# In the state loop of a decoder kernel, the decay's zeros are written by GpSimd instead of VectorE

## The chip, the cores and the metric

The kernel runs on 1 core of one Trainium2 chip. The metric is the device time of one execution in microseconds (us). Engine names in the profile: PE is TensorE's matmul, PEld its weight load, DVE VectorE, ACT ScalarE, POOL GpSimd, SP SyncE (here the engine that issues most DMAs). A name with a q, such as DVEq or SPq, is the instruction queue in front of that engine.

## The reference, cut to what matters

Two decoder layers, each attention, cross-attention and feed-forward with a residual and a layer norm after each. The change touches only the first one, a selective state-space layer over B = 8 sequences of L = 100 steps, D = 512 channels and N = 16 states:

```python
A   = -jnp.exp(A_log)                          # (D, N)
A_d = jnp.exp(A * delta[..., None])            # the decay
B_d = (A_d - 1.0) / A * Bm[:, :, None, :]      # the input's factor
def step(h, inputs):                           # scanned over the 100 steps
    h = Ad_t * h + Bd_t * x_t[..., None]       # h starts at zero
    y = jnp.einsum('bdn,bn->bd', h, C_t)
```

The kernel runs all 8 sequences of a channel as one scan over T = 800 columns. So that a sequence does not carry its state into the next, the decay is set to zero at the first step of each: 8 columns, 100 apart.

## The kernel before, in words

Channels lie on the 128 partitions in KD = 4 groups. One **round** of the state loop handles one group of channels and one state: 64 rounds, unrolled. `AD`, `U`, `W`, `HS` and `V` each hold 2 buffers of 128x800 f32, taken by turns, so `AD[:, i % 2]` is the decay of round i. In a round:

- ScalarE writes the decay with an Exp (L1239), once the scan of two rounds ago has read that buffer (`ad_free`). Between these it evacuates key and value banks of PSUM (L1223, L1224, L1229).
- VectorE, for round i, in this order: the input product U of round i+1 (`scaled_input`, L1649), eight zeros into AD of round i (L1655), the scan of round i (L1658), the weighted input W of round i+1 (`weighted_input`, L1714), the output V of round i (`output`, L1665), and the low parts of 0, 1 or 2 keys (`keys_low`, L1676). `summed` (L1684) comes once in mid-loop, and at the end.
- TensorE adds V into four PSUM banks with an identity matmul (L768), and between rounds makes the next layer's keys (L745) and values (L749): 96 such products in 64 rounds. VectorE's scan of round i waits on `v_used`, that TensorE has read V of round i-2.
- SyncE stores keys (L548, four DMAs per key) and values (L551), loads the rows B and C (L535), and now and then a sequence of the context (L510). Key slots are three: ScalarE's L1223 waits until the stores of the key three before have landed.
- GpSimd issues two loads of the last layer's weights (L1501) and then waits in `unit_pool` for `wt_full` (L1505), which VectorE signals only after the loop (L1780). In between it has no work.

The semaphores around the change: `w_done` is raised once before the loop by 2 and then by 1 with every W, so `w_done >= i + 3` says that W of round i is written, and with it that AD of round i has been read by the product. `rz` is raised by the zeros and waited for by the scan. There are two branches, chosen by the data of A; in the one run here (`v.Else()`), W of round i+1 is made right behind the scan of round i. GpSimd's instructions are the same for both branches.

```python
for i in range(ROUNDS):
    if i + 1 < ROUNDS:
        scaled_input(i + 1)
    run_scan(i)
    if i + 1 < ROUNDS:
        weighted_input(i + 1)
    if i == 2 * N:
        summed(0)
    output(i)
    keys_low(i)
```

Of the kernel before, what the change touches and what calls it, by code (L numbers as in the profile page):

```python
# [16 lines left out]
B, L, D = 8, 100, 512  # L17
T = B * L
# [44 lines left out]
def program(nc, xT, vecs, small16, bcb, alog, ident_d, ones_d, rope_d, perm_d, mask_d, wiT, wrT, selT, bcT, dwT,  # L63
# [3 lines left out]
    with ctx:  # L67
# [3 lines left out]
        def sem(name):  # L71
            return ctx.enter_context(nc.semaphore(name))
# [22 lines left out]
        def at(off, *dims, rows=P, dt=F32):  # L95

            n = math.prod(dims)
            assert off + n <= (SPLIT_WORDS if dt == F32R else ARENA_WORDS), (off, n)
            v = (ARENA if dt == F32 else SPLIT)[0:rows, off:off + n]
            if len(dims) == 2:  # L100
                return v.rearrange("p (a b) -> p a b", a=dims[0])
            if len(dims) == 3:
                return v.rearrange("p (a b c) -> p a b c", a=dims[0], b=dims[1])
            return v
# [51 lines left out]
        AD, U, W, HS = (at(12800 + 2 * T * j, 2, T) for j in range(4))  # L156
# [37 lines left out]
        u_ready, w_done = sem("input_ready"), sem("input_read")  # L194
        rz, v_ready, v_used = sem("restart_set"), sem("output_ready"), sem("output_summed")
# [6 lines left out]
        NKV, ROUNDS, AHEAD, LATE = 2 * KD + SJ, N * KD, 10, 6  # L202
# [78 lines left out]
        def batches(eng, turn):  # L281

            turn(0, None, 0)
            with eng.Fori(0, B // 2 - 1) as two:
                turn(two * 2 + 1, two * 2, 1)
                turn(two * 2 + 2, two * 2 + 1, 0)
            turn(B - 1, B - 2, 1)
            turn(None, B - 1, 0)
# [75 lines left out]
        def units(b, prev, e):  # L364

            n, first = (4, FIRST_UNITS + 3 * B) if b is None else (3, b * 3 + FIRST_UNITS)
            return [(first + i, (FIRST_UNITS + e + i) % 2) for i in range(n)]
# [21 lines left out]
        def batches3(eng, turn):  # L389

            turn(0, None, None, 0)
            turn(1, 0, None, 1)
            with eng.Fori(0, B // 2 - 1) as two:
                turn(two * 2 + 2, two * 2 + 1, two * 2, 0)
                turn(two * 2 + 3, two * 2 + 2, two * 2 + 1, 1)
            turn(None, B - 1, B - 2, 0)
            turn(None, None, B - 1, 1)
# [80 lines left out]
        def tiles(eng, turn):  # L478

            turn(0, None, None, None, NU, 1)
            turn(1, 0, None, None, NU + 1, 0)
            turn(2, 1, 0, None, NU + 2, 1)
            with eng.Fori(0, (NT - 5) // 2) as two:
                turn(two * 2 + 3, two * 2 + 2, two * 2 + 1, two * 2, two * 8 + (NU + 6), 0)
                turn(two * 2 + 4, two * 2 + 3, two * 2 + 2, two * 2 + 1, two * 8 + (NU + 10), 1)
            turn(NT - 2, NT - 3, NT - 4, NT - 5, 4 * NT + NU - 14, 0)
            turn(NT - 1, NT - 2, NT - 3, NT - 4, 4 * NT + NU - 10, 1)
            turn(None, NT - 1, NT - 2, NT - 3, 4 * NT + NU - 6, 0)  # L490
            turn(None, None, NT - 1, NT - 2, 4 * NT + NU - 3, 1)
            turn(None, None, None, NT - 1, 4 * NT + NU, 0)
# [1002 lines left out]
        @block.gpsimd  # L1495
        def _(pool):
            pool.memset(eps_c[:, :], LN_EPS)
            pool.memset(ZERO, 0.0).then_inc(zero_ready, 1)

            def load_unit(u, slot):  # L1500
                pool.dma_start(RAW[slot], wf[:, bass.ds(u * D, D)]).then_inc(s_raw[slot], 16)  # L1501

            def unit_pool(u, us):

                pool.wait_ge(wt_full, u + 1)  # L1505
                pool.sem_inc(unit_seen, 1)
                pool.dma_start(wt_dram[:, bass.ds(u * D, D)], WTS[us]).then_inc(s_wst[us], 16)
                if not isinstance(u, int) or u + 2 < NU:
                    load_unit(u + 2, us)

            for us in range(2):
                load_unit(us, us)
            for u in range(FIRST_UNITS):
                unit_pool(u, u % 2)

            def qk_pool(b, prev, e):
                for u, us in units(b, prev, e):
                    unit_pool(u, us)

            batches(pool, qk_pool)  # L1520
            pool.wait_ge(rt_dve, 3)
            pool.wait_ge(xb_high, B)
            pool.wait_ge(s_zero, 16)
            for i in range(2):
                for b in range(B):
                    pool.indirect_dma_start(x_slots, bass.IndirectOffsetOnAxis(POSI[0:L, i * B + b:i * B + b + 1], 0), XTOK[b],
                                            None).then_inc(s_scat, 16)
            for e in range(2):
                pool.wait_ge(s_y[e], 16 + 16 * (NBLK // 2))
            pool.wait_ge(ck_low, NBLK * CHUNKS + FM)  # L1530
            for b in range(B):
                if b >= 4:
                    pool.wait_ge(xb_low, NBLK + b - 3)
                for i in range(2):
                    pool.indirect_dma_start(G[b % 4][i], None, y_slots,
                                            bass.IndirectOffsetOnAxis(POSI[0:L, i * B + b:i * B + b + 1], 0)).then_inc(s_g[b % 4], 16)
            pool.wait_ge(rot, 6)

            def attn1_pool(b, prev, old, e):

                if b is not None:
                    pool.wait_ge(sc_read, b + 1)
                    pool.tensor_copy(QB[e], QR[:, :, bass.ds(b * L, L)]).then_inc(qkb, 1)
                    pool.tensor_copy(KB[e], KR[:, :, bass.ds(b * L, L)]).then_inc(qkb, 1)

            batches3(pool, attn1_pool)
            pool.wait_ge(ln_out, 8)
            for e in range(2):
                for i in range(2):
                    pool.memset(PX[e][i][:, S:SJ * P], 0.0).then_inc(pad_ready, 1)  # L1550
            pool.memset(QZ[0].bitcast(F32), 0.0).then_inc(pad_ready, 1)
            pool.wait_ge(s_qst, stored_before + 128)
            pool.memset(QZ[1].bitcast(F32), 0.0).then_inc(pad_ready, 1)
            pool.wait_ge(ln_out, 9)

            def ffn_pool(a, g, d, l, piece, e):
                if a is not None:
                    if isinstance(a, int) and a == 2:
                        pool.wait_ge(ln_out, 10)
                    if g is not None:  # L1560
                        pool.wait_ge(xk_full, g + 1)
                    if isinstance(a, int) and a == NT - 1:

                        pool.memset(XB[1 - e][:, :, T - a * P:P], 0.0).then_inc(pad_ready, 1)
                        pool.wait_ge(pad_ready, 7)
                        pool.tensor_copy(XB[1 - e][:, :, 0:T - a * P], XT[:, :, a * P:T]).then_inc(xb_ready, 1)
                    else:
                        pool.tensor_copy(XB[1 - e], XT[:, :, bass.ds(a * P, P)]).then_inc(xb_ready, 1)

            tiles(pool, ffn_pool)  # L1570

        @block.vector
        def _(v):
# [77 lines left out]
            def run_scan(i):  # L1651

                r = i % 2
                v.wait_ge(w_done, i + 3)
                v.memset(AD[:, r, 0:T:L], 0.0).then_inc(rz, 1)  # L1655
                v.wait_ge(v_used, i + 1)
                v.wait_ge(rz, i + 1)
                v.tensor_tensor_scan(HS[:, r, :], AD[:, r, :], W[:, r, :], 0.0, ALU.mult, ALU.add).then_inc(ad_free, 1)  # L1658
# [29 lines left out]
            with v.If(any_tiny > 0):  # L1688
                softplus_end()
                for i in range(ROUNDS):  # L1690
                    c, n, w = place(i)
                    r = i % 2
# [15 lines left out]
            with v.Else():  # L1708
                def weighted_input(i):

                    r = i % 2
                    v.wait_ge(ad_ready, i + 1)
                    v.wait_ge(u_ready, i + 1)
                    v.scalar_tensor_tensor(W[:, r, :], AD[:, r, :], -1.0, U[:, r, :], ALU.add, ALU.mult).then_inc(w_done, 1)  # L1714

                softplus_end()
                scaled_input(0)
                weighted_input(0)
# [10 lines that stand above are left out]
# [508 lines left out]
```

## Time and profile before

| what | value |
|---|---|
| median of 3 runs | 2242.78 us (2239.03 to 2247.69) |
| the profiled execution's own time | 2242.42 us |
| its span, first to last instruction | 2240.8 us |
| TensorE, matmuls | busy 2014.1 us, 90% |
| VectorE | busy 1523.7 us, 68% |
| ScalarE | busy 897.1 us, 40% |
| GpSimd | busy 91.3 us, 4% |
| mean granted TensorE clock | 0.946 of full |

The span is the profiler's; the execution's own time is 1.62 us longer. The shares are means over all stages. The state loop is one stage, from about 82 to 413 us, and must be read by itself: there VectorE is busier than its mean, and GpSimd idle. Times in the timeline are counted from the span's start.

### The profile page before, as it was taken

The page shows a single profiled execution, that of the slowest core. Times are in us where ns is not written, and L with a number is a line of the kernel's source. Part 1 is how long each engine was busy: PE and PEld are TensorE (multiplying, and loading weights), DVE is VectorE, ACT ScalarE, POOL GpSimd, SP SyncE. Part 2 cuts the span into 40 slices and gives each one's busy share as a digit, 9 for nine tenths or more (in the row PEclk, how much of TensorE's full clock was granted, in tenths as well). Part 3 has the DMA queues.
Part 4 walks back from the last instruction along what each step waited for, and adds up shares of the span by engine and source line. Part 5 has one row for each costly group of instructions (what it writes and reads, how often), then busy time and mean ns, then how long its engine had stood idle before and what let it go on. Part 6 is the DMA issues. An engine that isn't in the chain of part 4 may idle for free.

```text
span 2240.8 us, 27519 instructions
## 1 busy us (share of the span) xinstructions
PE 2014.1 (90%) x9777; PEld 1353.1 (60%) x9777; DVE 1523.7 (68%) x2085; ACT 897.1 (40%) x1434; POOL 91.3 (4%) x134
## 2 busy tenths in 40 slices
PE   5899999899999879899999998899799999969986
PEld 2444444455666559777777784386488885534443
DVE  2799999777676743799999933273477771156674
ACT  2544344322112123688888821131266662011221
POOL 0000000011110101100000020000000000000000
PEclk9999999999999979999999999957899999989998
DMA  5566665462323312899999930000675520300000
GB/s 194 173 206 195 194 186 182 108 247 88 126 83 100 115 58 72 302 360 360 361 358 360 356 121 0 1 0 1 216 229 163 185 94 1 155 0 5 10 5 11
DMA packets 122973, 334.91 MB, mean 149 GB/s; under 512 B 31960, under 2 KB 61388, under 8 KB 105356
## 3 DMA queue, kind: packets, MB, share of 16 engines
q1 hardware_dynamic: 114540, 309.98, 40.2%
q0 software_dynamic: 8352, 23.87, 3.2%
q8 instruction: 48, 0.79, 0.1%
q14 instruction: 33, 0.27, 0.0%
HBM read 270.88 MB, written 62.92 MB: 149 GB/s over the span
## 4 chain that ended last, share of the span: by engine, by line
PE 67%; DVE 15%; issue 11%; ACT 5%; DMA 2%; POOL 1%; SPq 0%; DVEq 0%; ACTq 0%
PE PS L1144 6%; PE PS L906 6%; PE PS L815 5%; PE PS L826 4%; PE PS L929 3%; PE PS L1161 3%; PE PS L1037 3%; PE PS L910 3%; DVE ARENA L1665 3%; DVE ARENA L1649 2%; PE PS L960 2%; PE PS L1116 2%; PE PS L1123 2%; PE PS L1005 2%; PE PS L1049 2%
## 5 line engine op out<-in xcount | busy, mean ns | idle before, releaser
L1849 DVE TENSOR_TENSOR SPLIT<-REST,SPLIT 128x1024 fp32r<-128x1024 f32 x244 | 295.2, 1224 | 31.8 <-ACT SPLIT L1301 20.4
L1301 ACT ACTIVATE SPLIT<-REST 128x1024 fp32r<-128x1024 f32 x244 | 256.3, 1060 | 59.9 <-PE PS L933 37.4
L906 PE MATMUL PS<-SPLIT 128*128 128x512 f32 x640 | 172.4, 391 | 1.5 <-issue 1.5
L1433 ACT ACTIVATE SQ<-PS,ARENA 100x722 f32<-100x722 f32 x128 | 110.5, 864 | 70.3 <-DVE ARENA L2046 70.0
L2046 DVE TENSOR_REDUCE ARENA<-PS 100x1 f32<-100x722 f32 x128 | 115.9, 905 | 32.0 <-PE PS L1037 31.3
L906 PEld LDWEIGHTS PS<-SPLIT 128*128 128x128 f32 x640 | 121.0, 189 | 27.0 <-issue 1.8
L1144 PE MATMUL PS<-ARENA 128*128 128x512 f32 (+1 forms) x336 | 135.6, 564 | 0.7 <-ACT ARENA L1491 0.7
L1037 PE MATMUL PS<-SPLIT 128*100 128x362 f32 x512 | 119.9, 358 | 17.0 <-ACT SQ L1433 8.3
L768 PE MATMUL PS<-ARENA,ident 128*128 128x400 f32 x256 | 104.2, 531 | 31.4 <-DVE ARENA L1665 31.3
L749 PE MATMUL PS<-ARENA 128*128 128x512 f32 (+1 forms) x288 | 131.1, 594 | 0.0
L745 PE MATMUL PS<-ARENA 128*128 128x361 f32 x384 | 129.4, 477 | 0.0
L815 PE MATMUL PS<-ARENA 128*100 128x361 f32 x384 | 123.7, 473 | 4.9 <-ACT ARENA L1262 4.9
L1658 DVE TENSOR_TENSOR_SCAN ARENA<-ARENA 128x800 f32<-128x800 f32 x64 | 116.8, 1825 | 8.2 <-DVE ARENA L1655 1.4
L745 PEld LDWEIGHTS PS<-ARENA 128*128 128x128 f32 x384 | 75.0, 195 | 53.1 <-issue 12.3
L1144 PEld LDWEIGHTS PS<-ARENA 128*128 128x128 f32 x336 | 64.3, 193 | 68.7 <-issue 54.8
L826 PE MATMUL PS<-ARENA 128*128 128x400 f32 (+1 forms) x288 | 101.0, 510 | 2.0 <-issue 2.0
L910 PE MATMUL PS<-SPLIT 128*128 128x512 f32 x320 | 99.1, 391 | 0.0
L1239 ACT ACTIVATE ARENA<-ARENA 128x800 f32<-128x800 f32 x64 | 61.6, 962 | 92.6 <-DVE ARENA L1658 87.9
L1049 PE MATMUL PS<-ident,SQ 100*128 100x100 f32 x768 | 93.6, 258 | 4.6 <-ACT ARENA L1412 4.6
L768 PEld LDWEIGHTS PS<-ARENA,ident 128*128 128x128 f32 x256 | 46.8, 193 | 83.5 <-DVE ARENA L1665 51.7
L1037 PEld LDWEIGHTS PS<-SPLIT 128*100 128x100 f32 x512 | 78.6, 174 | 29.9 <-ACT SQ L1433 22.0
L815 PEld LDWEIGHTS PS<-ARENA 128*100 128x100 f32 x384 | 62.2, 168 | 52.2 <-ACT ARENA L1262 4.6
(293 smaller groups left out, 3647.3 us busy)
## 6 DMA issues: line engine op xcount, KB each, us to landing
REST<-in_wcr SPq DMA_DIRECT2D x120, 1024.0 KB, 5.6
ARENA<-bc_rows SPq DMA_DIRECT2D x32, 800.0 KB, 5.6
split_keys<-SPLIT SPq DMA_DIRECT2D x256, 90.2 KB, 3.4
SPLIT<-split_keys SPq DMA_DIRECT2D x8, 2888.0 KB, 10.2
ARENA<-in_ctxT SPq DMA_DIRECT2D x16, 1083.0 KB, 10.3
ARENA<-values SPq DMA_DIRECT2D x8, 1280.0 KB
values<-SQ SPq DMA_DIRECT2D x35, 256.0 KB, 4.2
ARENA<-in_wf POOLq DMA_DIRECT2D x33, 256.0 KB, 3.3
```

Source lines behind the costliest of these rows:

```text
L745: done = pe.matmul(PS[:, bank, 0:SH], xkw[:, c, m * P:(m + 1) * P], CT[b % 2][:, c, half * SH:(half + 1) * SH], start=(c == 0), stop=(c == ...
L749: done = pe.matmul(PS[0:width(j), bank, :], CT[b % 2][:, c, j * P:j * P + width(j)], xvw[:, c, :], start=(c == 0), stop=(c == KC - 1))
L768: last = pe.matmul(PS[:, 2 * (c % 2) + h, 0:HALF], ident[:, :], V[:, r % 2, h * HALF:(h + 1) * HALF], start=(n == 0), stop=(n == N - 1))
L815: last = pe.matmul(PS[0:L, 2 * (h % 2) + half, 0:SH], QP[e][:, k, h * L:(h + 1) * L], CT[e][:, k, half * SH:(half + 1) * SH], start=(k == ...
L826: last = pe.matmul(PS[:, 6 + m % 2, 0:H0 * L], CN[1 - e][0:width(j), j, m * P:(m + 1) * P], PT[0:width(j), j, :], start=(j == 0), stop=(j ...
L906: pe.matmul(PS[:, 2 * fh + w, :], XBK[e][part][:, n, :], CHW[slot][:, w, :], start=(n == 0 and part == 0), stop=False)
L910: done = pe.matmul(PS[:, 2 * fh + w, :], XBK[e][0][:, n, :], CLW[slot][:, w, :], start=False, stop=(n == KD - 1))
L1037: last = pe.matmul(PS[0:L, 2 * (h % 2) + half, 0:SH + 1], QZ[e][:, j % 2, head:head + L], KZ[e][:, m, first:first + SH + 1], start=(hl == ...
L1049: last = pe.transpose(PS[:, (4, 5, 7)[i], n * L:(n + 1) * L], PX[p % 2][t // SJ][:, t % SJ * P:(t % SJ + 1) * P], ident[0:L, 0:L])
L1144: last = pe.matmul(PS[:, 2 * p + w, 0:n], XQT[e][:, k, :], view[:, k, c0 // P:(c0 + n) // P, :], start=(k == 0), stop=(k == KD - 1))
L1301: act.activation(CHW[c % 4].rearrange("p j o -> p (j o)"), CR[slot][:, c % 2 * CW:(c % 2 + 1) * CW], ACT.Copy).then_inc(ck_high, 1)
L1849: v.tensor_tensor(CLW[c % 4].rearrange("p j o -> p (j o)"), CR[slot][:, c % 2 * CW:(c % 2 + 1) * CW], CHW[c % 4].rearrange("p j o -> p (j ...
```

## The change

For each of the 64 rounds the wait on `w_done` and the write of eight zeros leave VectorE's stream and stand in GpSimd's, behind its two first loads and ahead of `unit_pool`. The scan's waits on `v_used` and `rz` stay; `rz` is now raised by GpSimd.

```diff
@@ GpSimd
             for us in range(2):
                 load_unit(us, us)
+            for i in range(ROUNDS):
+                pool.wait_ge(w_done, i + 3)
+                pool.memset(AD[:, i % 2, 0:T:L], 0.0).then_inc(rz, 1)
             for u in range(FIRST_UNITS):
                 unit_pool(u, u % 2)
@@ VectorE
             def run_scan(i):

                 r = i % 2
-                v.wait_ge(w_done, i + 3)
-                v.memset(AD[:, r, 0:T:L], 0.0).then_inc(rz, 1)
                 v.wait_ge(v_used, i + 1)
                 v.wait_ge(rz, i + 1)
                 v.tensor_tensor_scan(HS[:, r, :], AD[:, r, :], W[:, r, :], 0.0, ALU.mult, ALU.add).then_inc(ad_free, 1)
```

## Rows read from the trace of the kernel before

**Rows 1.** Busy time of each engine in the stretch of the loop.
```profile
82.00:413.00 331.00, 299.59 (x816) 153.86 (x815) 318.43 (x379) 137.33 (x217) 0.00 (x0) 0.97 0.66 196
```
**Rows 2.** Waits from 82 to 415 us: who for whom, us, times, longest.
```profile
PE PS L768 <- DVE ARENA L1665: 31.3, 23, 4.4
...
DVE ARENA L1714 <- ACT ARENA L1239: 4.3, 3, 3.3
...
DVE ARENA L1658 <- DVE ARENA L1655: 1.4, 3, 0.5
DVE ARENA L1658 <- PE PS L768: 0.5, 1, 0.5
```
**Rows 3.** One line's instructions: count, ns min/median/max, first and last start.
```profile
L1658 DVE TENSOR_TENSOR_SCAN ARENA<-ARENA x64: 1824/1825/1826, 82.9 to 411.0; 128x800 f32<-128x800 f32 x64
...
L1655 DVE MEMSET ARENA<- x64: 65/65/65, 82.3 to 410.9; 128x8 f32 x64
```
**Rows 4.** Timeline of VectorE over one round (start us, us).
```profile
112.47 1.82 DVE L1658 TENSOR_TENSOR_SCAN ARENA<-ARENA 128x800 f32<-128x800 f32 x1
114.21 0.96 DVE L1714 SCALAR_TENSOR_TENSOR ARENA<-ARENA 128x800 f32<-128x800 f32 x1
115.09 1.04 DVE L1665 SCALAR_TENSOR_TENSOR ARENA<-ARENA 128x800 f32<-128x800 f32 x1
116.06 0.98 DVE L1649 TENSOR_TENSOR ARENA<-ARENA 128x800 f32<-128x800 f32 x1
117.00 0.07 DVE L1655 MEMSET ARENA<- 128x8 f32 x1
117.17 1.82 DVE L1658 TENSOR_TENSOR_SCAN ARENA<-ARENA 128x800 f32<-128x800 f32 x1
```
**Rows 5.** Timeline of VectorE where a scan started late.
```profile
153.08 1.83 DVE L1658 TENSOR_TENSOR_SCAN ARENA<-ARENA 128x800 f32<-128x800 f32 x1 [0.46 <-DVE ARENA L1655]
```
**Rows 6.** Waits of GpSimd from 0 to 520 us.
```profile
POOL quantised_weights L1507 <- DVE ARENA L1780: 506.9, 9, 446.0
```
**Rows 7.** GpSimd's memsets by shape: busy us, mean ns, idle before.
```profile
L1498 POOL MEMSET ARENA<- 128x400 f32 x1 | 0.4, 432 | 0.0
L1550 POOL MEMSET SQ<- 100x46 f32 x4 | 0.3, 134 | 83.1 <-DVE XT L148 83.1
...
L2226 POOL MEMSET const-float32-1.0<- 128x1 f32 x1 | 0.1, 100 | 0.0
```
**Rows 8.** Timeline: VectorE's instruction, and GpSimd's that waited for it.
```profile
1585.12 1.82 DVE L148 TENSOR_TENSOR XT<-R,RS 128x1600 f32<-128x1600 f32 x1
...
1587.01 0.35 POOL L1550 MEMSET SQ<- 100x46 f32 x4 [83.10 <-DVE XT L148]
```
**Rows 9.** Timeline where VectorE and GpSimd ran side by side, and one without.
```profile
2110.72 0.49 DVE L2117 TENSOR_SCALAR ARENA<-ARENA 128x512 f32<-128x512 f32 x1
...
2110.91 0.65 POOL L1564 MEMSET ARENA<- 128x384 f32 x1 [33.35 <-PE PS L1136]
2111.62 0.29 POOL L1566 COPY ARENA<-XT 128x128 f32<-128x128 f32 x1
...
2111.70 0.25 DVE L1750 TENSOR_SCALAR ARENA<-ARENA 128x24 f32<-128x24 f32 x1
...
2043.46 0.18 DVE L1750 TENSOR_SCALAR ARENA<-ARENA 128x24 f32<-128x24 f32 x1
```
**Rows 10.** Timeline of VectorE where ScalarE was late.
```profile
103.45 0.99 DVE L1714 SCALAR_TENSOR_TENSOR ARENA<-ARENA 128x800 f32<-128x800 f32 x1 [3.32 <-ACT ARENA L1239]
...
211.82 0.99 DVE L1714 SCALAR_TENSOR_TENSOR ARENA<-ARENA 128x800 f32<-128x800 f32 x1 [0.78 <-ACT ARENA L1239]
```
**Rows 11.** Pieces of the chain that ended last: start us, us, what.
```profile
92.18 9.28 DMA split_keys<-SPLIT
...
410.97 2.19 DMA split_keys<-SPLIT
```
**Rows 12.** Timeline of TensorE: where it was furthest behind VectorE.
```profile
114.36 1.51 PE L768 MATMUL PS<-ARENA,ident 128*128 128x400 f32 x4
```

## The prediction

> **What bounds the kernel now.** Over the whole span TensorE leads, but the change lies in one stage, so I read that stage alone. The windows give 318.4 us of VectorE busy in 331 us, TensorE 299.6, ScalarE 137.3, GpSimd 0.0 [rows 1]. The reader is to see that VectorE, not TensorE, is the nearest to full. The waits confirm the direction: TensorE stood 31.3 us for VectorE's output, and VectorE stood 4.3 us for ScalarE, 0.5 us for TensorE, and 1.4 us between its own zeros and its own scan [rows 2]. So each us taken from VectorE's stream in the loop is taken from the stage, up to where another engine's chain ends later. What follows the loop (layer norm, then queries on TensorE) waits for VectorE's last sum, so a gain in the loop moves the rest as it is.
>
> **What is removed from VectorE.** There are 64 memsets of 65 ns [rows 3]. Their busy time, 64 x 0.065 = 4.2 us, is the lower bound of what they cost. The timeline of a round shows more [rows 4]. From start to start: scan to L1714 1.74, L1714 to L1665 0.88, L1665 to L1649 0.97. Their durations are 1.82, 0.96 and 1.04, so each successor starts 0.07 to 0.08 us before its predecessor is recorded as ended. The zeros break this twice. They start 0.94 us behind L1649's start (duration 0.98: an overlap of only 0.04), and the scan starts 0.17 us behind the zeros, of which 0.065 are the memset and 0.10 the scan's wait for a result of its own engine. Without the zeros the scan follows L1649, on which it does not depend. I take the overlap that the other three pairs have, so it starts 0.98 - 0.08 = 0.90 us behind L1649, where it now takes 0.94 + 0.17 = 1.11 us. **That is 0.21 us per round**, 64 x 0.21 = 13.4 us. A floor for this term, if the start stays where the zeros start now, is 64 x 0.17 = 10.9 us. I take 0.21, because L1714 also carries two waits and still overlaps. A round's wait on `w_done` goes with the memset; it was long fulfilled.
>
> In three rounds the scan came later still, as at 153.08, with 0.46 us idle behind the zeros where 0.10 is usual [rows 2, 5]. Nothing in the data was late there. It may be a hiccup of the instruction stream that a 65 ns instruction can't cover and a 0.98 us one can. Between 0 and 3 x 0.36 = 1.1 us go with it; I take 0.5.
>
> **What is added to GpSimd, and its cover.** 64 waits and 64 memsets. GpSimd has nothing else until 446 us later [rows 6]: its first two loads are issued ahead of them, and what is queued behind, the store of the first weight unit, waits for work that VectorE does after the loop. The added steps therefore delay nothing on its queue; no DMA is moved. The price of 128x8 is not in the trace. The nearest rows are 100 ns for 128x1 and 134 ns for 100x46, and 432 ns for 128x400 is the far end [rows 7]; I take 0.11. GpSimd starts 0.07 us after the instruction that it waits for ends (1585.12 + 1.82 = 1586.94, start 1587.01) [rows 8], and I give VectorE the same to see its signal: 0.07 + 0.11 + 0.07 = 0.25 us. The cover runs from the end of L1714, 114.21 + 0.96 = 115.17, to the new start of the scan, 116.06 + 0.90 = 116.96: 1.79 us, in a round without keys, and more with one. In the first round, which has no output before its scan, it is some 0.9 us. So the addition costs nothing, with 1.5 us to spare; if GpSimd took 432 ns it would cost nothing either.
>
> **Whether the two engines disturb each other.** During the cover VectorE runs instructions that read two tensors of SBUF. No row has GpSimd beside such a one. What there is: a GpSimd memset of 384 columns took 0.65 us where one of 400 took 0.43, when it began inside VectorE's L2117; and VectorE's small L1750 took 0.25 us beside a GpSimd copy where it takes 0.18 otherwise [rows 7, 9]. So both can be held. Bounds: GpSimd held for 0 to all of the cover, VectorE held for 0 to the 0.11 us of the memset per round. I take 0 for both; even a hold for a whole L1665 (1.04 us) lies within the cover.
> The Trainium skill speaks against the change here: "GPSIMD Engine Reference", section "Key points", names contention with VectorE's instructions in a 2-port mode or with two SBUF inputs, and by it alone rivals 1 and 2 below would be likely. "SBUF — State Buffer", section "Who interferes with whom", narrows it: two SBUF inputs contend with a GpSimd instruction that reads SBUF, not with one that only writes, and a memset only writes. By that the cost is zero.
>
> **What doesn't come through.** Three times VectorE waited for ScalarE [rows 2]. The largest, 3.32 us at 103.45 [rows 10], hangs on a key store that took 9.28 us from 92.18 [rows 11], among the bulk loads issued ahead of the loop. Those don't come earlier, so what rounds 0 to 3 gain, 4 x 0.21 = 0.8 us, is lost there. In the second (0.78 us, at 211.82) the slow store starts when VectorE's L1676 says so, two scans before the stall, so the stall grows by 2 x 0.21 = 0.4; the third likewise, 0.4. A stall or two that are just hidden now may show, 0.2. At the end of the loop the last keys go round a chain of store, ScalarE and VectorE that begins with a store at 410.97 [rows 11], right behind an instruction of VectorE; I take 0.3 us for its being not wholly in step. Together 2.1 us. TensorE keeps 31.3 - 12 = 19 us of slack. Where it is furthest behind, its L768 for round 4 ran at 114.36 to 115.9 and the scan that needs it started at 117.17 [rows 4, 12]: 1.3 us of room.
>
> **Sum.** 13.4 + 0.5 - 2.1 = 11.8 us off the profiled execution: 2242.42 - 11.8 = 2230.6 us. The median of the runs is 0.36 us above that execution, so 2231.0 us, 0.53% less. About 0.5% (11.2 us) is what a measurement of this kernel can tell from no change, and my sum lies almost on it.
>
> **Rivals.**
> 1. *GpSimd comes through only when VectorE stands still* (ends slower). If it is held through the run of back-to-back instructions, the zeros are written after L1649's end, and the scan starts 0.98 + 0.07 + 0.11 + 0.07 = 1.23 us behind L1649's start, not 1.11: 64 x 0.12 = 7.7 us more, 2250.5. It passes 0.5% only if the memset takes over 0.11 + (11.2 - 7.7)/64 = 0.17 us. For it: the hold of 0.22 us in [rows 9]. Against: that was one instruction long. 0.10.
> 2. *VectorE is held by each GpSimd memset* for its 0.11 us: the gain is 64 x 0.10 = 6.4, less 1.5 of stalls: 2237.9. For it: the 0.25 against 0.18 [rows 9]; against: there GpSimd read SBUF, here it doesn't. 0.08.
> 3. *Others take the gain*: VectorE's idle time shows few rounds bound elsewhere, but the key slots and TensorE's bursts lie close behind. If half of the gain is spent so, 2236.9. 0.10.
> 4. *Little was there to remove*: the scan's two waits cost by themselves what the zeros seemed to cost, and only 64 x 0.065 = 4.2 us go: 2238.6. Against: L1714 with two waits starts at once. 0.07.
>
> **How the numbers follow.** The forecast has 0.65. Its own spread is from the floor 10.9 - 2.1 = 8.8 us (2234) to 13.4 + 1.1 - 1.0 = 13.5 us (2229.3), and about 6 in 10 of it lie beyond 11.2 us: 0.40 faster. The rest of it, 0.25, and rivals 2 to 4, 0.25, are within 0.5%, as is a little under half of rival 1. With some chance for a cost on that side that I don't see: faster 0.40, same 0.53, slower 0.07. The range reaches from 2227.5 us (noise of a median of few runs below 2229.3) over rivals 2, 3 and 4 to 2242; it leaves out rival 1.
>
> **What would show it.** In the changed profile: no memset on VectorE in the loop; 64 on GpSimd at L1515 or so, each starting 0.1 us behind L1714's end and done over 1 us before the scan; the scan 0.90 us behind L1649; a round without a key of 4.5 us (it was 4.70), first to last scan 316 us where it was 328.1 [rows 3]; VectorE's other durations unchanged; TensorE's wait for L1665 near 20 us. If VectorE waits for GpSimd's zeros, rival 1 holds; if L1665 or L1649 grows, rival 2; if the waits for ScalarE or TensorE grow by more than 3 us, rival 3; if the scan keeps 1.0 us or more to L1649, rival 4.

## The result, and the profile after

The changed kernel takes 2230.72 us (median of 5, 2229.47 to 2232.76) against 2242.78 us before: 12.1 us less, ratio 0.9947 (95% interval 0.9931 to 0.9962). The interval is clear of no change, but it reaches from 0.38% to 0.69% less, and so lies on both sides of the 0.5% that the prediction named. The changed kernel's profiled execution took 2230.39 us, with a span of 2228.8 us against 2240.8.

First the windows, to see where the 12 us are. This is the stretch behind the loop, in the kernel before and in the changed one; both begin 2.0 us behind the start of the last scan. The columns are the window and its length in us, the busy time of PE, PEld, DVE, ACT and POOL, then granted clock, DMA share and GB/s.

```profile
413.00:2240.80 1827.80, 1657.61 (x8796) 1169.34 (x8794) 1170.58 (x1663) 731.01 (x1173) 89.32 (x126) 0.94 0.40 141
```

```profile
401.20:2228.80 1827.60, 1656.27 (x8792) 1168.65 (x8790) 1170.46 (x1663) 730.55 (x1173) 89.25 (x126) 0.94 0.40 141
```

From 413.0 us before and from 401.2 us after the rest lasts the same, 1827.8 and 1827.6 us. All of the gain lies in the loop. The loop's window in the changed kernel, and who waited there:

```profile
82.00:403.00 321.00, 295.33 (x826) 153.41 (x825) 313.54 (x318) 138.61 (x220) 7.20 (x64) 0.99 0.68 203
```

```profile
POOL ARENA L1515 <- DVE ARENA L1715: 387.4, 64, 79.2
...
PE PS L768 <- DVE ARENA L1666: 25.7, 25, 5.4
...
DVE ARENA L1715 <- ACT ARENA L1239: 7.3, 3, 4.6
```

(Lines have moved: the input product L1649 is now L1652, the scan L1659, the weighted input L1715, the output L1666, the keys' low parts L1677.) GpSimd's zeros waited for VectorE, as they should; no row has VectorE waiting for GpSimd, and both waits of the scan [rows 2] are gone. TensorE waited 25.7 us where it was 31.3. The wait for ScalarE grew from 4.3 to 7.3 us. The lines of the scan and of the zeros, and a round of VectorE and then of GpSimd in the same time:

```profile
L1659 DVE TENSOR_TENSOR_SCAN ARENA<-ARENA x64: 1812/1820/1830, 82.8 to 399.1; 128x800 f32<-128x800 f32 x64
...
L1515 POOL MEMSET ARENA<- x64: 111/112/114, 82.1 to 397.4; 128x8 f32 x64
```

```profile
112.62 1.81 DVE L1659 TENSOR_TENSOR_SCAN ARENA<-ARENA 128x800 f32<-128x800 f32 x1
114.35 0.96 DVE L1715 SCALAR_TENSOR_TENSOR ARENA<-ARENA 128x800 f32<-128x800 f32 x1
115.23 1.04 DVE L1666 SCALAR_TENSOR_TENSOR ARENA<-ARENA 128x800 f32<-128x800 f32 x1
116.20 0.98 DVE L1652 TENSOR_TENSOR ARENA<-ARENA 128x800 f32<-128x800 f32 x1
117.10 1.82 DVE L1659 TENSOR_TENSOR_SCAN ARENA<-ARENA 128x800 f32<-128x800 f32 x1
...
115.37 0.11 POOL L1515 MEMSET ARENA<- 128x8 f32 x1 [5.26 <-DVE ARENA L1715]
```

Against [rows 4] the reader sees one distance change by more than 0.01 us: the scan starts 0.90 us behind the start of the product (116.20 to 117.10), where it was 1.11. The round is 4.48 us instead of 4.70. GpSimd starts 0.06 us after the weighted input's end (115.31) and is done at 115.48, 1.62 us ahead of the scan. From the first scan to the last it is 316.3 us, 11.8 less than before [rows 3].

What was given back stands in the timeline of VectorE, at the three stalls, and in the chain:

```profile
104.03 0.99 DVE L1715 SCALAR_TENSOR_TENSOR ARENA<-ARENA 128x800 f32<-128x800 f32 x1 [4.58 <-ACT ARENA L1239]
...
208.15 0.99 DVE L1715 SCALAR_TENSOR_TENSOR ARENA<-ARENA 128x800 f32<-128x800 f32 x1 [1.45 <-ACT ARENA L1239]
...
347.56 0.99 DVE L1715 SCALAR_TENSOR_TENSOR ARENA<-ARENA 128x800 f32<-128x800 f32 x1 [1.22 <-ACT ARENA L1239]
```

```profile
92.83 9.20 DMA split_keys<-SPLIT
```

Before they were 3.32 and 0.78 us [rows 10], and 0.25 us for the third, at 357.06. The slow store ahead of the first stall is the same as before, 9.20 us where it was 9.28 [rows 11].

### The profile page after: what moved, and what is told of

It reads as the page before. It is cut to its first block, busy times and chain, and to the rows that moved or that the text cites. A ratio compares the mean times of both kernels' runs of the same rounds, so it can differ in the third digit from the quotient of the medians.

```text
span 2228.8 us, 27519 instructions
## 1 busy us (share of the span) xinstructions
PE 2006.8 (90%) x9777; PEld 1351.1 (61%) x9777; DVE 1516.5 (68%) x2021; ACT 896.3 (40%) x1434; POOL 98.5 (4%) x198
## 4 chain that ended last, share of the span: by engine, by line
PE 67%; DVE 13%; issue 12%; ACT 5%; DMA 2%; SPq 1%; POOL 1%; DVEq 0%; ACTq 0%
PE PS L1144 6%; PE PS L906 6%; PE PS L815 5%; PE PS L826 4%; PE PS L929 4%; PE PS L1161 3%; PE PS L1037 3%; PE PS L910 3%; DVE ARENA L1652 2%; PE PS L960 2%; PE PS L1116 2%; PE PS L1123 2%; PE PS L1049 2%; PE PS L1005 2%; PE PS L1059 2%
## 5 line engine op out<-in xcount | busy, mean ns | idle before, releaser
L2047 DVE TENSOR_REDUCE ARENA<-PS 100x1 f32<-100x722 f32 x128 | 115.9, 905 | 32.1 <-PE PS L1037 31.3
L768 PE MATMUL PS<-ARENA,ident 128*128 128x400 f32 x256 | 100.8, 517 | 25.7 <-DVE ARENA L1666 25.7
L1659 DVE TENSOR_TENSOR_SCAN ARENA<-ARENA 128x800 f32<-128x800 f32 x64 | 116.5, 1820 | 0.0
```

Of the source, the lines that this page charges most:

```text
L768: last = pe.matmul(PS[:, 2 * (c % 2) + h, 0:HALF], ident[:, :], V[:, r % 2, h * HALF:(h + 1) * HALF], start=(n == 0), stop=(n == N - 1))
```

## The experiments

Each was compared with the kernel before on the same chip; the kernel before had medians of 2242.65, 2241.82 and 2242.43 us in the three sets. "Loop" is the distance from the first to the last scan in the profile: 328.1 us before, 316.3 changed.

**The changed kernel once more.**

> The changed kernel once more beside the kernel before: ratio 0.9947 within 0.0015, so 11 to 13 us less than before.

2229.92 us, ratio 0.9946 (0.9932 to 0.9959). The gain repeats.

**No zeros.**

```diff
-            for i in range(ROUNDS):
-                pool.wait_ge(w_done, i + 3)
-                pool.memset(AD[:, i % 2, 0:T:L], 0.0).then_inc(rz, 1)
...
-                v.wait_ge(rz, i + 1)
+                v.wait_ge(w_done, i + 3)
```

> The zeros are left out altogether, so each sequence carries its state into the next; the scan waits for its own input product instead. Theory (GpSimd's write costs VectorE nothing): same as the changed kernel, 2230.7 us within 1.5, and the scan still 0.90 us behind the start of the product before it. Rival (GpSimd's write beside VectorE holds it, or the cross-engine signal costs time): faster than the changed kernel by 2 to 7 us, and a smaller distance from product to scan or shorter VectorE instructions.

2229.81 us, ratio 0.9938 (0.9916 to 0.9960), loop 316.7 us. The scan and VectorE's wait for ScalarE in its trace:

```profile
L1656 DVE TENSOR_TENSOR_SCAN ARENA<-ARENA x64: 1808/1816/1826, 82.2 to 398.8; 128x800 f32<-128x800 f32 x64
```

```profile
DVE ARENA L1712 <- ACT ARENA L1239: 7.6, 3, 4.8
```

With no zeros anywhere the loop is no shorter than with GpSimd's. That is the ceiling of the change (all that moving the zeros away can give), and it is reached: GpSimd's 64 waits and writes cost the path nothing that can be measured.

**The zeros early, on VectorE.**

```diff
                     output(i)
+                    if i + 1 < ROUNDS:
+                        zeros(i + 1)        # the wait on w_done and the memset, taken out of run_scan
                     keys_low(i)
```

> The zeros stay on VectorE but stand behind the output, one long instruction ahead of the scan that needs them. Theory (of the 0.21 us per round, 0.10 was the scan's wait for its own engine's result, and it goes with the distance): 0.10 to 0.13 us per round come back against the zeros next to the scan, so about 0.07 to 0.11 us per round over the changed kernel, 2235.5 to 2238 us, and 0.90 us from product to scan. Rival (any zeros on VectorE cost a full 0.17 to 0.21 us wherever they stand): 2241 to 2243 us. Rival (only the 65 ns are paid, overlap kept): 2233 us.

2232.57 us, ratio 0.9950 (0.9931 to 0.9969), loop 317.0 us: below my 2235.5, at the second rival. A round of VectorE without keys:

```profile
114.03 1.04 DVE L1668 SCALAR_TENSOR_TENSOR ARENA<-ARENA 128x800 f32<-128x800 f32 x1
115.01 0.98 DVE L1649 TENSOR_TENSOR ARENA<-ARENA 128x800 f32<-128x800 f32 x1
115.04 0.07 DVE L1654 MEMSET ARENA<- 128x8 f32 x1
115.91 1.81 DVE L1661 TENSOR_TENSOR_SCAN ARENA<-ARENA 128x800 f32<-128x800 f32 x1
```

The output is followed by the product after 0.98 us instead of 0.97, and the product by the scan after 0.90. The memset's record lies inside the product's, so its 65 ns are no time of their own in the stream: it costs 0.01 to 0.02 us. The scans that came 0.35 us or more too late are gone here as well, though VectorE still executes the 64 memsets. So nearly all of the 0.21 us per round were due to where the zeros stood: short, and right ahead of an instruction that waited for them. The change's gain in the loop, 11.8 us, is 11.1 us without GpSimd. That the median is 2.8 us above the kernel without zeros isn't explained by the loop (0.3 us). In the profiled executions the rest lies behind the loop, where the two kernels do the same: from the last scan to the end 1831.1 us against 1829.1. The changed kernel shows both lengths too, 1829.7 in its first profile and 1831.2 in the second, so this is scatter.

**GpSimd late, by one or three writes.**

```diff
                 pool.wait_ge(w_done, i + 3)
+                for j in range(1):          # 3 in the second kernel
+                    pool.wait_ge(pad_done, 1 * i + j)
+                    pool.memset(RS[:, :], 0.0).then_inc(pad_done, 1)
                 pool.memset(AD[:, i % 2, 0:T:L], 0.0).then_inc(rz, 1)
```

> GpSimd writes 800 columns of an unused buffer, about 0.77 us, between its wait and the zeros. Theory (cover 1.79 us in a round without keys, 2.23 with one): zeros ready some 1.1 us after the end of the weighted input, still ahead of the scan in all rounds but the first; 2230.7 us within 2. Rival (the cover is thinner than the timeline says, or VectorE suffers from GpSimd's writing): 2235 us or more, with VectorE waiting for GpSimd or longer VectorE instructions.

2230.52 us, ratio 0.9939 (0.9919 to 0.9960), loop 316.4 us. The write took 0.76 us. Only the first scan came late by it, 1.06 us behind its product instead of 0.90; from then on it cost nothing.

> Three such writes, about 2.5 us with their waits, between GpSimd's wait and the zeros. Theory: the zeros come 2.75 us after the end of the weighted input, so late by 0.95 us in 12 rounds without keys, by 0.5 in 41 with one and by 0.1 in 10 with two, plus the lost overlap of 0.08: about 38 us of waiting of VectorE for GpSimd, some of it in place of its other waits; 2262 to 2272 us. Rival (other engines have enough slack behind VectorE to absorb it): under 2250 us.

2256.22 us, ratio 1.0051 (1.0035 to 1.0067), loop 339.7 us: slower than before, but by less than I expected. The waits of the scan, then VectorE's timeline and GpSimd's in one round:

```profile
DVE ARENA L1663 <- POOL ARENA L1519: 21.8, 51, 1.7
DVE ARENA L1663 <- PE PS L769: 3.9, 8, 0.8
```

```profile
117.32 1.82 DVE L1663 TENSOR_TENSOR_SCAN ARENA<-ARENA 128x800 f32<-128x800 f32 x1 [0.76 <-POOL ARENA L1519]
...
114.75 2.42 POOL L1518 MEMSET RS<- 128x800 f32 x3 [2.91 <-DVE ARENA L1719]
117.10 0.11 POOL L1519 MEMSET ARENA<- 128x8 f32 x1
```

The zeros end at 117.21 and the scan starts at 117.32: 0.11 us from GpSimd's end to VectorE's start, not the 0.07 I took. So VectorE does wait, as rival 1 feared, once GpSimd needs more than the cover. The cover is as read, 1.79 us in a round without keys: 0.9 us of work was free, and with 2.5 us there were 51 waits, 0.31 us in most rounds with a key and 0.76 in the one shown, without. The eight waits put down to TensorE have the same two sizes, so they are most likely the same wait. My 38 us were too many: I had 2.75 us from the weighted input's end to VectorE's start where it was 117.32 - 114.69 = 2.63, added the overlap of 0.08 us per round that the cover had already counted, and gave 10 rounds two keys where the trace has at most 6. Also, the stalls behind ScalarE shrank to one of 1.5 us, since VectorE came later anyway.

**GpSimd busy beside VectorE, writing or copying.**

```diff
                 pool.memset(AD[:, i % 2, 0:T:L], 0.0).then_inc(rz, 1)
+                if i + 1 < ROUNDS:
+                    pool.wait_ge(pad_done, i)
+                    pool.memset(RS[:, 0:HALF], 0.0).then_inc(pad_done, 1)
+                    # in the second kernel: pool.tensor_copy(RS[:, 0:HALF], RS[:, HALF:T]),
+                    # and RS is written once ahead of the loop
```

> GpSimd writes 400 more columns of an unused buffer per round, behind the zeros, off the path and beside VectorE's output and input products, which read two SBUF tensors. Theory (a GpSimd instruction that only writes does not disturb these): 2230.7 us within 1.5, VectorE's durations unchanged, the write 0.43 us long as it is alone. Rival (they share a path): GpSimd's write grows or VectorE's output grows from 1.05 us towards 1.4, up to 2250 us.

2229.76 us, ratio 0.9942 (0.9927 to 0.9957), loop 316.2 us. The write in its trace:

```profile
L1519 POOL MEMSET RS<- x63: 430/431/434, 81.9 to 392.2; 128x400 f32 x63
```

It took 430 to 434 ns each time, as the one of 432 that ran alone [rows 7].

> The same place, but GpSimd copies 400 columns, so it reads SBUF too. If reading is what collides with VectorE's two-input instructions, as the Trainium skill has it (SBUF — State Buffer, Who interferes with whom): either the copy is held until VectorE has a gap, with its own duration growing from 0.52 to over 1 us and the next zeros at risk, or VectorE's next instruction is held by up to 0.5 us per round, 2230 to 2262 us. If the two don't collide: 2230.7 us within 1.5 and a copy of 0.52 us.

2245.88 us, ratio 1.0021 (1.0012 to 1.0031), loop 332.9 us, 16.7 more than with the write. The copies and the keys' low parts, then one round of VectorE and of GpSimd:

```profile
L1520 POOL COPY RS<-RS x63: 516/1233/4252, 80.8 to 407.5; 128x400 f32<-128x400 f32 x63
...
L1682 DVE TENSOR_TENSOR SPLIT<-SQ,SPLIT x64: 521/841/847, 77.3 to 423.0; 128x361 fp32r<-128x361 f32 x64
```

```profile
119.25 1.04 DVE L1671 SCALAR_TENSOR_TENSOR ARENA<-ARENA 128x800 f32<-128x800 f32 x1
120.22 0.84 DVE L1682 TENSOR_TENSOR SPLIT<-SQ,SPLIT 128x361 fp32r<-128x361 f32 x1
120.98 0.98 DVE L1657 TENSOR_TENSOR ARENA<-ARENA 128x800 f32<-128x800 f32 x1
...
119.39 0.11 POOL L1517 MEMSET ARENA<- 128x8 f32 x1 [0.91 <-DVE ARENA L1720]
119.43 1.23 POOL L1520 COPY RS<-RS 128x400 f32<-128x400 f32 x1
```

The copy, 0.52 us at its shortest, begins inside the output and takes 1.23 us, and VectorE's next instruction takes 0.84 us instead of 0.53. The lengths fit a copy that is held until the output ends and then holds what follows; the trace shows only the lengths. In three rounds the copy took 3.80 to 4.25 us, across several instructions of VectorE. From the first to the last scan VectorE is busy for 328.5 us, against 309.0 beside the write; the loop grew by a little less, because the stalls behind ScalarE shrank by 2.8 us in return.

By the page "SBUF — State Buffer" of the Trainium skill, section "Who interferes with whom", a VectorE instruction with two SBUF inputs contends with a GpSimd instruction that reads SBUF and not with one that only writes it. The two runs agree: nothing measurable beside the write, 16.7 us beside the copy. VectorE instructions with one input were not tried beside either, so the hold of 0.22 us on GpSimd's write in [rows 9] stays unexplained.

**The stalls.** The next layer's weights are loaded in 15 pieces, one every third round, first in the changed kernel and then in the one before. In a third kernel the context is cut up too.

```diff
-                sp.dma_start(dst, src).then_inc(s_wb, 16)        # four loads, ahead of the loop
             for r in range(ROUNDS + 2):
+                if r >= 5 and (r - 5) % 3 == 0 and (r - 5) // 3 < len(pieces):
+                    dst, src = pieces[(r - 5) // 3]
+                    sp.dma_start(dst, src).then_inc(s_wb, 16)
...
-            pe.wait_ge(s_wb, 64)
+            pe.wait_ge(s_wb, 240)
```

> The changed kernel with the next layer's weights, four loads issued together ahead of the loop, cut into 15 pieces and issued one every third round from round 5. Theory (the 9.2 us key store and the 4.6 us stall of VectorE at 104 us come from those loads): the stall at round 3 falls below 1.5 us, 2226 to 2228.5 us. Rival (the stall comes from the context load and the key stores themselves): stall stays over 3 us, 2230 us or more; and the pieces may make new small stalls behind their own issue.

2224.16 us, ratio 0.9923 (0.9909 to 0.9936), loop 311.5 us.

```profile
DVE ARENA L1717 <- ACT ARENA L1241: 2.6, 2, 1.4
```

The stall of 4.6 us is gone altogether, so it came from the four loads, and the loop is 4.8 us shorter. Key stores issued between 88 and 104 us landed after 3.9 us in the median, where it was 8.7. The time fell by more than I gave it.

> The same spreading in the kernel before. Theory (the stalls ate about 2 us of the change's gain, the first of them 0.8): 2238.5 to 2241 us, and the spread kernel with GpSimd's zeros is 12 to 14 us faster than this one, against 12.1 without spreading. Rival (the stalls took nothing from the gain): the difference between the two spread kernels is 12.1 us or less.

2238.30 us, ratio 0.9985 (0.9976 to 0.9994), loop 324.5 us.

```profile
DVE ARENA L1716 <- ACT ARENA L1241: 0.9, 2, 0.7
```

The median lies 0.2 us under my range. Between the two spread kernels lie 14.1 us (2238.30 - 2224.16), just over the 12 to 14 that I gave; in the loop it is 13.0, against 11.8 in the loop without spreading. So the first stall did take some 1.2 us of the gain. The two stalls that are left still grow from one spread kernel to the other, from 0.9 to 2.6 us together.

```diff
-                        load_ctxT(b, b % 2)      # one DMA of 1.1 MB
+                            sp.dma_start(CT[b % 2][:, c, :], ctxT[b, c * P:(c + 1) * P, :]).then_inc(s_ct[b % 2], 16)
+                            # for c = 0, 1, 2, two rounds apart; TensorE's waits on s_ct count the pieces
```

> The spread weights, and each context load inside the loop cut into three pieces, two rounds apart. Theory (VectorE's two stalls left, 1.36 and 1.23 us near 202 and 341 us, come from key stores of 6.9 us issued right behind a context load of 1.1 MB): both fall below 0.5 us, and the time by about 2 us, 2221.5 to 2223.5 us. Rival (they come from the two key reads that fall in one round there): stalls of 1 us or more stay, 2224 us.

2221.89 us, ratio 0.9910 (0.9896 to 0.9923), loop 308.7 us. It is the fastest of all, 20.5 us below the kernel before beside it. No wait of VectorE for ScalarE is left in the loop, and its windows show the engine full:

```profile
82.00:392.00 310.00, 291.71 (x818) 151.98 (x817) 310.00 (x313) 137.03 (x216) 7.09 (x63) 0.99 0.71 209
```

## Why the prediction came out as it did

The forecast was 2231.0 us, the measured median 2230.72; the loop was forecast at 316 us from first to last scan and took 316.3. But two terms were mis-sized, the late scans and the stalls, and they nearly cancelled. That the sum came within 0.3 us is in part luck; the main term is not.

- **The place of the zeros, 0.21 us per round.** Measured 1.11 - 0.90 = 0.21, and the ceiling without zeros gives the same. The choice of 0.21 over the floor of 0.17 was right: the lost overlap came back.
- **The split of it was wrong in one part.** I called the memsets' busy time, 64 x 0.065 = 4.2 us, the lower bound of what they cost, and rival 4 rests on it. Placed away from the scan a memset costs 0.01 to 0.02 us, some 1 us in all. The sum did not use this bound.
- **The scans that came late still.** I took 0.5 us, from three scans. There were four, the last one put down to TensorE [rows 2], each 0.35 to 0.40 us later than usual: about 1.5 us. None of them is left. So the size was off by 1.0 us. They are not random: counted from 0, they are the scans of rounds 0, 13, 39 and 52, and the spread kernel with zeros on VectorE has them in the same four rounds.

```profile
148.85 1.82 DVE L1660 TENSOR_TENSOR_SCAN ARENA<-ARENA 128x800 f32<-128x800 f32 x1 [0.46 <-DVE ARENA L1657]
...
283.83 1.82 DVE L1660 TENSOR_TENSOR_SCAN ARENA<-ARENA 128x800 f32<-128x800 f32 x1 [0.46 <-DVE ARENA L1657]
...
350.60 1.82 DVE L1660 TENSOR_TENSOR_SCAN ARENA<-ARENA 128x800 f32<-128x800 f32 x1 [0.46 <-PE PS L770]
```

  That fits something tied to a place in the instruction stream, which a short instruction can't cover, but the cause was not tested and stays open.
- **GpSimd's write.** 112 ns against my 0.11 us, 0.06 us after its wait, 1.62 us to spare. Neither engine held the other; rivals 1 and 2 fall, by the ceiling and by the write beside VectorE. Both holds are seen only where GpSimd reads: the copy was drawn out to 3.80 us and more in three rounds, and it held VectorE in nearly all.
- **The stalls, 2.1 us in the sum.** The three grew by 1.26, 0.67 and 0.97 us, 2.9 together, where I had 0.8, 0.4 and 0.4, 0.2 for new ones and 0.3 for the end of the loop. No new one appeared, and nothing was lost at the end of the loop. The first was right in kind: it swallowed all that was gained ahead of it, 4 x 0.21 and the late first scan's 0.40, together 1.24 us. For the second, two rounds give 0.43 us, as I had it; the rest is the key store behind it, which took 6.93 us (from 199.22) where it took 6.70 (from 203.12). The third has both: its store took 6.71 us where it took 6.53, and a late scan stood just ahead of it (354.98 us, 0.46 idle before it). So the late scans at the first and third stall stand on both sides of the sum, gained and lost again, and that is a good part of why it closed. Why the two stores took longer was not tested.
- **TensorE.** I expected about 20 us of waiting; it was 25.7, because its busy time in the loop fell as well, 299.6 to 295.3 us [rows 1], at a granted clock of 0.99 against 0.97. Rival 3 does not hold: about a fifth of what was removed in the loop went to the stalls (2.9 us), not half, and nothing to TensorE.
- **The start of the loop.** Not in the sum: in the changed kernel's profile the product ahead of the first scan starts at 81.94 us instead of 81.36. This hides nearly all of what the first scan gained, 0.21 and 0.40 us.

## What to carry to other kernels

Price a short instruction by what its neighbours do, not by its busy time: 65 ns ahead of an instruction that waits for them cost 0.21 us, and next to independent ones 0.02. Before giving such work to another engine, look for a place in its own stream; here that gave nearly the same, with no second engine to mind. And when a stage gets faster, look at who waits for bulk loads in it: spreading them gave another 8 us on the same chip (2229.92 to 2221.89).

## What the runs showed of the hardware

- GpSimd's copy of 128x400 beside VectorE's two-input instructions took 0.52 to 4.25 us and lengthened the loop by 16.7 us in 63 rounds; its write of the same size took 0.43 us and cost nothing.
- VectorE's scan started 0.11 us after the end of the GpSimd write that it waited for (117.21 to 117.32), GpSimd's write 0.06 us after the end of the VectorE instruction that it waited for (115.31 to 115.37).
- A memset of VectorE can be recorded wholly inside the instruction that stands behind it in the program (product 115.01 to 115.99, memset at 115.04).
- Key stores of 90 KB landed after 2.1 us at the least and 3.6 us in the median of the loop; one took 9.2 us behind four loads of 0.8 to 1 MB and one 6.9 us behind one of 1.1 MB. With these loads cut in pieces, the stalls of VectorE were gone.
